# Two reorderings in the first stage of a graph-network kernel: sum matmuls between the score matmuls, and running means ahead of the attention rows in the last steps

## The chip, the cores and the metric

The kernel runs on one core of a Trainium2 chip. The metric is device microseconds (us) of one execution, the median of several runs. A core has five engines that run at the same time and wait for one another through semaphores: TensorE (PE in the profile, with its weight loads as PEld), VectorE (DVE), ScalarE (ACT), GpSimd (POOL) and SyncE (SP, which here only issues DMAs). The kernel gives each engine a list of its own, and a wait in that list holds up all that stands behind it.

## The reference, cut to what matters

Two graph layers work on 100,000 nodes of 64 features and 50,000 edges that are sorted by destination. The first layer is an attention layer with batch norms and a feed-forward block, and its attention is what the change touches:

```
h     = relu(layernorm(x))
xl, xr = h @ W_l + b_l, h @ W_r + b_r          # 4 heads of 64
score = einsum(leaky_relu(xl[src] + xr[dst]), att)
alpha = softmax of score over the edges of one dst
x2    = segment_sum(alpha * xl[src], dst).mean(heads) + bias
h     = batch_norm(h + x2); h = batch_norm(h + relu(h@W1+b1)@W2+b2)
x     = x + h
```

The second layer gathers again by `src` and `dst` and sums gated messages. The batch norm needs sums and sums of squares over all nodes, so the first stage also adds up, for the rows that attention alters, what attention changes in them.

## The kernel before

The kernel has a few stages, each closed by a barrier of all engines. The first one is the subject. It first streams all nodes through a layer norm (98 tiles of 1024 rows), then it works on edges, in 98 units of 512 (four groups of 128). GpSimd gathers the raw rows of both ends of every edge with indirect DMAs during both parts (line 462, eight a unit); when it is through with the gathers, it scatters finished attention rows of the first 46 units into `z_rows` (line 472, four a unit). The scatters of the other 52 units are left to the next stage.

The edge part is a hand-made software pipeline of 115 steps (98 units plus a depth of 17). In step `base` each engine works on several units at once, each a number of steps behind: `t.has(lag, EU)` says whether unit `base - lag` exists. The lags that matter are READY = 4 (turn the rows, project them, score them), SPREAD = 15 (spread the softmax weights over the feature partitions, form the running weighted mean), SPREAD + 1 = 16 (project the mean to the 64 attention outputs, form the rows that replace the nodes' rows) and SPREAD + 2 = 17 (the sum matmuls). Every seventh step closes a batch of seven units, whose softmax denominators are carried from edge to edge by scans; the steps 0 to 3 after that have extra small operations on VectorE, ScalarE and TensorE. I call these batch steps by their phase 0 to 3, and the other three of seven plain steps.

The order of work on each engine in a step, as far as the change goes:

- TensorE: the spread (line 529), the turn (536, 540), the attention matmuls into `pA` (553), the four sum matmuls into one row of PSUM bank 2 (561), the projection (576), the linear part of the score (582, which needs only the turned rows `HT`), a wait for ScalarE's relu, and the relu part of the score (586). The turn, projection and scores exist only while READY has units left.
- VectorE: the layer norm's row sums, `pr` (823: spread weights times rows), the attention rows `AB` (829, from `pA`), `Z` (838), `ZH` (866), a running mean (scan, 773), `QD` (874), a second running mean (773), the layer norm's scale (372).
- ScalarE: the copies of the turned rows (658 to 660), `keep` (670: one minus the weight, which the scans need), the relu (675), the store of `Z` to `o_rows` (689).

The waits that tie these together: a scan needs both `keep` pieces; the next spread needs both scans (it overwrites `pB`); `AB` needs the attention matmuls of the unit before; the projection needs all three copies of ScalarE; the relu part of the score needs both relus.

From step 102 on (98 + READY) no unit is left to score. Steps 102 to 112 are the drain: spread, `pr`, `keep`, scans, attention matmuls, rows and sums only. Steps 102 to 105 are at the same time the batch steps 0 to 3 of the last batch.

Of the kernel before, what the change touches and what calls it, by code (L numbers as in the profile page):

```python
# [34 lines left out]
GROUPS = 4  # L35
# [47 lines left out]
def await_unit(eng, sem, turn, lag, per=1):  # L83

    eng.wait_ge(sem, (turn.unit(lag) + 1) * per)
# [26 lines left out]
def build(nc, a, out):  # L112
# [4 lines left out]
    EU = EP // UNIT  # L117
# [24 lines left out]
    with ExitStack() as top:  # L142
# [20 lines left out]
        sum_edges = ps[2][0:1, 0:2 * D]  # L163
# [9 lines left out]
        with ExitStack() as c:  # L173
# [24 lines left out]
            READY = 4  # L198
            FIRST = READY + BU
            SPREAD = FIRST + 4  # L200
# [4 lines left out]
            ends = sb(c, "ends", [P, EC])  # L205
# [54 lines left out]
            ABQD = sb(c, "ABQD", [P, RING, GROUPS, 2, D])  # L260
# [60 lines left out]
            qd_ready = sem(c, "qd_ready")  # L321
            z_summed = sem(c, "z_summed")
# [21 lines left out]
            def batch(t, phase):  # L344
                i = t.base - FIRST - phase
                return i // BU if i >= 0 and i % BU == 0 and i // BU < NB else None
# [140 lines left out]
            def _(eng):  # L487
# [13 lines left out]
                for k in range(2):  # L501
                    mm = eng.transpose(pT[0][:, k * P:k * P + P], wlr[:, k * P:k * P + P], ident[:, :])
# [4 lines left out]
                for k in range(2):  # L507
                    mm = eng.matmul(pT[1][D:D + HEADS, HEADS:HEADS + 1], att_lin[:, k], bsum[:, k:k + 1],
                                    start=(k == 0), stop=(k == 1))
# [9 lines left out]
                def carry_matmul(carry):  # L519
                    return eng.matmul(pP, ends_from[:, :], carry, start=True, stop=True)  # L520

                def edges(t):
                    if t.has(SPREAD, EU):
                        u = t.unit(SPREAD)
                        b, n = u // BU, u % BU
                        eng.wait_ge(b_ready, b + 1)
                        await_free(eng, gm_ready, t, SPREAD, 1, 2)
                        for k in range(2):
                            eng.matmul(pB[k][:, :], seld[32 * k:32 * k + 32, n], B[32 * k:32 * k + 32, b % 2],
                                       start=True, stop=True).then_inc(share_spread, 1)  # L530
                    if t.has(READY, EU):
                        s = t.slot(READY, GHELD)
                        await_unit(eng, e_.h_ready, t, READY)
                        await_free(eng, relu_ready, t, READY, 1, 2)
                        for g in range(GROUPS):
                            mm = eng.transpose(pT[0][:, g * P:g * P + P],
                                               G[:, s, 1 + 2 * g:3 + 2 * g].rearrange("p s d -> p (s d)"),
                                               ident[:, :])
                        for g in range(GROUPS):
                            mm = eng.transpose(pT[1][:, g * P:g * P + P],  # L540
                                               G[:, s, 2 * g:2 + 2 * g].rearrange("p s d -> p (s d)"),
                                               ident[:, :])
                        mm.then_inc(turned, 1)
                    b = batch(t, 3)
                    if b is not None:
                        eng.wait_ge(carry_d_ready, b + 1)
                        carry_matmul(CD[:, b * BU:b * BU + BU]).then_inc(carry_d_out, 1)
                    if t.has(SPREAD + 1, EU):
                        await_unit(eng, gm_ready, t, SPREAD + 1, 2)
                        await_free(eng, ab_ready, t, SPREAD + 1, 1)  # L550
                        for g in range(GROUPS):
                            for k in range(2):
                                mm = eng.matmul(pA[:, g * D:g * D + D],  # L553
                                                GM[:, t.slot(SPREAD + 1), k, g * P:g * P + P],
                                                wfq[:, k, :], start=(k == 0), stop=(k == 1))
                        mm.then_inc(att_out, 1)
                    if t.has(SPREAD + 2, EU):
                        u, s = t.unit(SPREAD + 2), t.slot(SPREAD + 2)
                        await_unit(eng, qd_ready, t, SPREAD + 2)
                        for g in range(GROUPS):  # L560
                            mm = eng.matmul(sum_edges, ends[:, u * GROUPS + g:u * GROUPS + g + 1],
                                            ABQD[:, s, g].rearrange("p k d -> p (k d)"),
                                            start=(u == 0 and g == 0), stop=False, skip_group_check=True)
                        mm.then_inc(z_summed, 1)
                    b = batch(t, 0)
                    if b is not None:
                        eng.wait_ge(row_m_ready, b + 1)
                        if b > 0:
                            eng.wait_ge(carry_d_ready, b)
                        ends_matmul(ROW[:, 0], BU).then_inc(ends_m_out, 1)  # L570
                    if t.has(READY, EU):
                        u = t.unit(READY)
                        b, n = u // BU, u % BU
                        await_unit(eng, turned_taken, t, READY, 3)
                        for k in range(2):
                            eng.matmul(pT[k][:, :], wlr[:, k * P:k * P + P], HT[:, t.slot(READY, 2)],  # L576
                                       start=True, stop=True).then_inc(pre_ready, 1)
                        if n == 0 and b > 0:
                            eng.wait_ge(score_taken, b)
                        last = n == BU - 1 or u == EU - 1  # L580
                        for k in range(2):
                            eng.matmul(pS[32 * k:32 * k + 32, :], linb[:, n, k], HT[:, t.slot(READY, 2)],
                                       start=(n == 0), stop=False, skip_group_check=True)
                        await_unit(eng, relu_ready, t, READY, 2)
                        for k in range(2):
                            mm = eng.matmul(pS[32 * k:32 * k + 32, :], attb[:, n, k], lk(t, k),
                                            start=False, stop=last, skip_group_check=True)
                        mm.then_inc(score_ready, 1)
                    b = batch(t, 0)
                    if b is not None:  # L590
                        eng.wait_ge(carry_m_ready, b + 1)
                        if b > 0:
                            eng.wait_ge(din_ready, b)
                        carry_matmul(CM[:, b * BU:b * BU + BU]).then_inc(carry_m_out, 1)
                    b = batch(t, 2)
                    if b is not None:
                        eng.wait_ge(row_d_ready, b + 1)
                        ends_matmul(ROW[:, :, :].rearrange("p i n -> p (i n)"), 2 * BU).then_inc(ends_d_out, 1)
# [103 lines left out]
            def _(eng):  # L702
# [75 lines left out]
                def edges(t):  # L778
# [39 lines left out]
                    if t.has(SPREAD, EU):  # L818
                        await_unit(eng, turned_taken, t, SPREAD, 3)
                        await_unit(eng, share_spread, t, SPREAD, 2)  # L820
                        await_free(eng, gm_ready, t, SPREAD, 2, 2)
                        for k in range(2):
                            eng.tensor_tensor(pr(t, k), pB[k][:, :], HH[:, t.slot(SPREAD, HELD)],
                                              ALU.mult).then_inc(pr_ready, 1)
                    if t.has(SPREAD + 1, EU):
                        s = t.slot(SPREAD + 1)
                        await_unit(eng, att_out, t, SPREAD + 1)
                        await_free(eng, z_summed, t, SPREAD + 1)
                        eng.tensor_tensor(AB[:, s], pA[:, 0:GROUPS * D].rearrange("p (g d) -> p g d", g=GROUPS),
                                          cb[:, :].unsqueeze(1).to_broadcast([P, GROUPS, D]),  # L830
                                          ALU.add).then_inc(ab_ready, 1)
# [30 lines left out]
                    if t.has(SPREAD + 1, EU):  # L862
# [3 lines left out]
                        eng.tensor_tensor(ZH[:, t.slot(SPREAD + 1, 2)], Z[:, s],  # L866
                                          G[:, t.slot(SPREAD + 1, GHELD), 2:2 * GROUPS + 1:2, :],
                                          ALU.add).then_inc(zh_ready, 1)
                    if t.has(SPREAD, EU):
                        running_mean(t, 0)  # L870
                    if t.has(SPREAD + 1, EU):
                        s = t.slot(SPREAD + 1)
                        await_unit(eng, zh_ready, t, SPREAD + 1)
                        eng.tensor_tensor(QD[:, s], ZH[:, t.slot(SPREAD + 1, 2)], AB[:, s], ALU.mult
                                          ).then_inc(qd_ready, 1)
                    if t.has(SPREAD, EU):
                        running_mean(t, 1)
                    b = batch(t, 0)
                    if b is not None:
# [931 lines left out]
```

## Time and profile before

| | |
|---|---|
| median of 3 runs | 3472.88 us (3470.78 to 3476.72) |
| the profiled execution | 3487.94 us, span 3486.2 us |
| busy share of the span | TensorE 81%, VectorE 80%, GpSimd 62%, ScalarE 49% |
| mean granted clock of TensorE | 0.896 |

The span is the time from the first to the last instruction of the profiled execution; its start is zero in all rows. The first stage ends at about 1383 us. The clock column of a row (PEclk) is a share of TensorE's full 2.4 GHz; 0.5 is its lower level, 1.2 GHz. In a timeline row, the bracket at the end gives the idle time of the engine ahead of the instruction and the instruction that ended it.

### The profile page before, as it was taken

The page shows a single profiled execution, that of the slowest core. Times are in us where ns is not written, and L with a number is a line of the kernel's source. Part 1 is how long each engine was busy: PE and PEld are TensorE (multiplying, and loading weights), DVE is VectorE, ACT ScalarE, POOL GpSimd, SP SyncE. Part 2 cuts the span into 40 slices and gives each one's busy share as a digit, 9 for nine tenths or more (in the row PEclk, how much of TensorE's full clock was granted, in tenths as well). Part 3 has the DMA queues.
Part 4 walks back from the last instruction along what each step waited for, and adds up shares of the span by engine and source line. Part 5 has one row for each costly group of instructions (what it writes and reads, how often), then busy time and mean ns, then how long its engine had stood idle before and what let it go on. Part 6 is the DMA issues. An engine that isn't in the chain of part 4 may idle for free. (4 is left out here: it accounts for less than half of the span.)

```text
span 3486.2 us, 49454 instructions
## 1 busy us (share of the span) xinstructions
PE 2828.0 (81%) x13076; PEld 1422.2 (41%) x13076; DVE 2771.5 (80%) x4488; ACT 1694.3 (49%) x3638; POOL 2150.9 (62%) x1964
## 2 busy tenths in 40 slices
PE   5776899999899876996899997666666388888887
PEld 0002344444444444442344442444443245545454
DVE  8994788888889874564456665999998499999996
ACT  5664555555555531442455553333333266666664
POOL 6777777777777773777000001888888775655555
PEclk9999999999999975998899998788887689898988
DMA  7884333333333221643333333666666344444442
GB/s 223 247 250 123 82 88 91 91 88 88 90 88 91 82 58 52 196 131 87 100 110 110 110 109 97 194 202 200 200 199 191 98 143 134 139 139 132 141 134 78
DMA packets 351673, 453.83 MB, mean 130 GB/s; under 512 B 84215, under 2 KB 185318, under 8 KB 351466
## 3 DMA queue, kind: packets, MB, share of 16 engines
q10 hardware_dynamic: 166014, 258.72, 23.3%
q1 hardware_dynamic: 122732, 133.74, 12.2%
q0 software_dynamic: 62720, 58.88, 8.3%
q8 instruction: 97, 1.59, 0.2%
q14 instruction: 110, 0.90, 0.1%
HBM read 287.97 MB, written 168.59 MB: 131 GB/s over the span
## 5 line engine op out<-in xcount | busy, mean ns | idle before, releaser
L462 POOL DMA_INDIRECT Gr<-in_x,gidx x784 | 835.7, 1066 | 257.8 <-issue 231.7
L1418 POOL DMA_INDIRECT Gr<-y_rows,gidx x392 | 496.3, 1266 | 614.0 <-DMA gidx<-in_src_groups 494.9
L1429 POOL DMA_INDIRECT out_rows<-Oe,sidx x392 | 425.7, 1086 | 276.2 <-ACT Oe L1493 181.4
L1111 ACT ACTIVATE R<-ps,b1c 128x512 f32<-128x512 f32 x294 | 202.2, 690 | 348.6 <-PE ps L1222 333.1
L1222 PE MATMUL ps<-XT,w 64*128 64x512 f32 x1176 | 293.8, 618 | 0.0
L1211 PE MATMUL ps<-R,w 128*64 128x512 f32 x1176 | 286.2, 607 | 1.2 <-ACT R L1111 0.7
L1160 DVE TENSOR_SCALAR R<-ps,b1c 128x512 f32<-128x512 f32 x294 | 220.6, 751 | 81.6 <-PE ps L1222 76.4
L1074 POOL DMA_INDIRECT z_rows<-late,late_idx x208 | 202.7, 974 | 115.2 <-issue 65.9
L773 DVE TENSOR_TENSOR_SCAN GM<-ps,GM,X_nodes 128x512 f32<-128x512 f32 x194 | 247.5, 1276 | 1.0 <-ACT ps L670 0.4
L472 POOL DMA_INDIRECT z_rows<-Os,oidx x184 | 190.3, 1034 | 63.6 <-issue 53.4
L553 PE MATMUL ps<-wfq,GM 128*128 128x64 f32 x1568 | 223.1, 304 | 2.3 <-DVE GM L773 2.3
L553 PEld LDWEIGHTS ps<-wfq,GM 128*128 128x128 f32 x1568 | 217.0, 222 | 17.4 <-issue 14.3
L576 PE MATMUL ps<-HT,wlr 128*128 128x512 f32 x392 | 205.1, 648 | 19.6 <-ACT HH L660 19.6
L1702 PE MATMUL ps<-wo,HD 128*128 128x64 f32 x784 | 164.2, 293 | 62.9 <-DVE AG L1657 62.9
L1713 PE MATMUL ps<-HS,wv 128*64 128x512 f32 x196 | 131.5, 759 | 85.0 <-ACT HS L1480 85.0
L1680 PE MATMUL ps<-bh,ones 128*128 128x512 f32 x196 | 142.1, 814 | 70.6 <-ACT HT_s L1467 70.6
L675 ACT ACTIVATE hn<-ps,bsum 128x512 f32<-128x512 f32 x196 | 124.1, 684 | 149.4 <-PE ps L576 149.2
L658 ACT ACTIVATE HT<-ps 128x512 f32<-128x512 f32 x98 | 58.5, 597 | 274.5 <-PE ps L540 272.5
L1519 ACT ACTIVATE EX<-ps,bt 64x512 f32<-64x512 f32 x98 | 66.9, 683 | 246.4 <-PE ps L1716 244.3
L1467 ACT ACTIVATE HT_s<-ps 128x512 f32<-128x512 f32 x98 | 58.5, 597 | 257.2 <-PE ps L1691 257.2
L1222 PEld LDWEIGHTS ps<-XT,w 64*128 64x128 f32 x1176 | 101.7, 187 | 189.1 <-issue 189.1
L493 PE MATMUL ps<-hn,ones 128*1 128x512 f32 x196 | 101.6, 600 | 95.1 <-ACT hh L620 95.1
(226 smaller groups left out, 6700.3 us busy)
## 6 DMA issues: line engine op xcount, KB each, us to landing
X_nodes<-in_x ACTq DMA_DIRECT2D x196, 256.0 KB, 3.1
X_edges<-x_ends ACTq DMA_DIRECT2D x196, 256.0 KB, 2.7
z_rows<-hn ACTq DMA_DIRECT2D x98, 256.0 KB, 2.1
x_ends<-Gr SPq DMA_DIRECT2D x98, 256.0 KB, 2.1
Zt<-z_rows SPq DMA_DIRECT2D x98, 256.0 KB
y_rows<-Y SPq DMA_DIRECT2D x98, 256.0 KB
Y_nodes<-y_rows ACTq DMA_DIRECT2D x98, 256.0 KB, 3.2
out_rows<-On ACTq DMA_DIRECT2D x98, 256.0 KB
```

Of the source, the lines that this page charges most:

```text
L462: eng.indirect_dma_start(out=Gr[:, t.slot(), 2 * g + side, :], out_offset=None, in_=a["x"], in_offset=bass.IndirectOffsetOnAxis(ap=gidx[:, ...
L472: eng.indirect_dma_start(out=z_rows, out_offset=bass.IndirectOffsetOnAxis(ap=oidx[:, t.slot(), g:g + 1], axis=0), in_=Os[:, t.slot(), g, : ...
L553: mm = eng.matmul(pA[:, g * D:g * D + D], GM[:, t.slot(SPREAD + 1), k, g * P:g * P + P], wfq[:, k, :], start=(k == 0), stop=(k == 1))
L576: eng.matmul(pT[k][:, :], wlr[:, k * P:k * P + P], HT[:, t.slot(READY, 2)], start=True, stop=True).then_inc(pre_ready, 1)
L773: eng.tensor_tensor_scan(GM[:, s, k], pB[k][:, :], pr(t, k), 0.0 if t.first(SPREAD) else GM[:, (s - 1) % RING, k, UNIT - 1:UNIT], ALU.mult ...
L1074: eng.indirect_dma_start(out=z_rows, out_offset=bass.IndirectOffsetOnAxis(ap=late_idx[:, u, g:g + 1], axis=0), in_=late[:, u, g * D:g * D ...
L1111: eng.activation(R[:, t.slot(1, 2), 0, k], pH[2 * k][:, :], ACT.Relu, bias=b1c[:, k:k + 1]).then_inc(relu_a, 1)
L1160: eng.tensor_scalar(R[:, t.slot(1, 2), 1, k], pH[2 * k + 1][:, :], b1c[:, k:k + 1], 0.0, ALU.add, ALU.max).then_inc(relu_v, 1)
L1211: mm = eng.matmul(o[q * D:q * D + D, :], w2[:, k, :], R[:, t.slot(2, 2), q, k], start=(k == 0), stop=(k == 1))
L1222: eng.matmul(pH[2 * k + q][:, :], w1[q * D:q * D + D, k * P:k * P + P], XT[q * D:q * D + D, t.slot(1)], start=True, stop=True).then_inc(hi ...
L1418: eng.indirect_dma_start(out=Gr[:, i % RING, g, :], out_offset=None, in_=y_rows, in_offset=bass.IndirectOffsetOnAxis(ap=gidx[:, EU - 1 - i ...
L1429: eng.indirect_dma_start(out=out, out_offset=bass.IndirectOffsetOnAxis(ap=sidx[:, i, g:g + 1], axis=0), in_=Oe[:, i % RING, g, :], in_offs ...
```

## The change

On TensorE the sum matmuls move from behind the attention matmuls to a place between the linear and the relu part of the score (a new function `sums(t)`); where nothing is scored any more, they stand behind the batch's small matmul of phase 0. On VectorE, from step 102 on, both running means stand right behind `pr`, ahead of `AB`, `Z`, `ZH` and `QD`; before step 102 nothing changes there. Nothing is added or removed.

```diff
+                def sums(t):
+                    if t.has(SPREAD + 2, EU):
+                        u, s = t.unit(SPREAD + 2), t.slot(SPREAD + 2)
+                        await_unit(eng, qd_ready, t, SPREAD + 2)
+                        for g in range(GROUPS):
+                            mm = eng.matmul(sum_edges, ends[:, u * GROUPS + g:u * GROUPS + g + 1],
+                                            ABQD[:, s, g].rearrange("p k d -> p (k d)"),
+                                            start=(u == 0 and g == 0), stop=False, skip_group_check=True)
+                        mm.then_inc(z_summed, 1)
...
                         mm.then_inc(att_out, 1)
-                    if t.has(SPREAD + 2, EU):
-                        u, s = t.unit(SPREAD + 2), t.slot(SPREAD + 2)
-                        await_unit(eng, qd_ready, t, SPREAD + 2)
-                        for g in range(GROUPS):
-                            mm = eng.matmul(sum_edges, ends[:, u * GROUPS + g:u * GROUPS + g + 1],
-                                            ABQD[:, s, g].rearrange("p k d -> p (k d)"),
-                                            start=(u == 0 and g == 0), stop=False, skip_group_check=True)
-                        mm.then_inc(z_summed, 1)
                     b = batch(t, 0)
...
                             eng.matmul(pS[32 * k:32 * k + 32, :], linb[:, n, k], HT[:, t.slot(READY, 2)],
                                        start=(n == 0), stop=False, skip_group_check=True)
+                        sums(t)
                         await_unit(eng, relu_ready, t, READY, 2)
...
                         mm.then_inc(score_ready, 1)
+                    else:
+                        sums(t)
...
                                               ALU.mult).then_inc(pr_ready, 1)
+                        if t.base >= EU + READY:
+                            running_mean(t, 0)
+                            running_mean(t, 1)
                     if t.has(SPREAD + 1, EU):
...
-                    if t.has(SPREAD, EU):
+                    if t.has(SPREAD, EU) and t.base < EU + READY:
                         running_mean(t, 0)
...
-                    if t.has(SPREAD, EU):
+                    if t.has(SPREAD, EU) and t.base < EU + READY:
                         running_mean(t, 1)
```

## Rows read from the trace of the kernel before

**Rows 1.** Busy time by engine in stretches of the first stage; PEclk, DMA share, GB/s.

```profile
740.00:920.00 180.00, 166.00 (x903) 87.38 (x902) 159.79 (x265) 100.56 (x195) 140.37 (x131) 0.98 0.33 90
1262.70:1305.70 43.00, 27.36 (x122) 18.01 (x120) 29.92 (x51) 8.07 (x12) 33.10 (x33) 0.57 0.21 57
1305.70:1382.00 76.30, 59.03 (x228) 38.99 (x228) 38.68 (x60) 8.15 (x14) 32.38 (x33) 0.51 0.12 36
```

**Rows 2.** Timeline at the end of the first stage: start, duration, engine, line.

```profile
1378.76 3.19 PE L561 MATMUL ps<-ABQD,ends 128*1 128x128 f32 x16
1383.36 0.25 SPq L1015 DMA_DIRECT2D vec<-in_L_gnn_gamma  x1
```

**Rows 3.** Timeline of GpSimd: its last scatter of the stage.

```profile
1346.86 0.97 POOL L472 DMA_INDIRECT z_rows<-Os,oidx  x1 [0.30 <-issue]
```

**Rows 4.** Timeline: a unit's last scatter, and the load that waits for its landing.

```profile
1326.03 0.97 POOL L472 DMA_INDIRECT z_rows<-Os,oidx  x1 [0.31 <-issue]
...
1328.25 0.33 SPq L441 DMA_DIRECT2D Os<-o_rows  x1
```

**Rows 5.** Timeline of one plain step, to the next step's spread.

```profile
546.14 1.90 PE L553 MATMUL ps<-wfq,GM 128*128 128x64 f32 x16
...
547.44 0.59 ACT L660 ACTIVATE HH<-ps 64x512 f32<-64x512 f32 x1
547.97 1.03 PE L561 MATMUL ps<-ABQD,ends 128*1 128x128 f32 x8
...
548.08 0.42 DVE L829 TENSOR_TENSOR ABQD<-ps,cb 128x256 f32<-128x256 f32 x1 [1.38 <-PE ps L553]
...
548.93 1.98 PE L576 MATMUL ps<-HT,wlr 128*128 128x512 f32 x4
...
551.32 1.27 DVE L773 TENSOR_TENSOR_SCAN GM<-ps,GM,X_nodes 128x512 f32<-128x512 f32 x1
...
552.27 1.05 PE L586 MATMUL ps<-hn,attb 128*32 128x512 f32 x4 [0.37 <-ACT hn L675]
...
553.26 1.13 PE L529 MATMUL ps<-B,seld 32*128 32x512 f32 x4
```

**Rows 6.** Timeline of TensorE where phase 2 of a batch begins.

```profile
572.58 1.13 PE L529 MATMUL ps<-B,seld 32*128 32x512 f32 x4 [0.72 <-DVE GM L773]
...
575.55 3.47 PE L553 MATMUL ps<-wfq,GM 128*128 128x64 f32 x16
...
583.48 1.05 PE L582 MATMUL ps<-HT,linb 128*32 128x512 f32 x4
```

**Rows 7.** Timeline of TensorE: the spread that follows phase 3 of the next batch.

```profile
666.05 1.13 PE L529 MATMUL ps<-B,seld 32*128 32x512 f32 x4 [1.17 <-DVE B L905]
```

**Rows 8.** Timeline of one step of the drain.

```profile
1355.42 2.07 PE L529 MATMUL ps<-B,seld 32*128 32x512 f32 x4 [2.43 <-DVE GM L773]
...
1357.42 3.67 PE L553 MATMUL ps<-wfq,GM 128*128 128x64 f32 x16
1357.60 1.29 DVE L823 TENSOR_TENSOR X_nodes<-ps,HH 128x512 f32<-128x512 f32 x2 [2.32 <-issue]
1358.32 1.18 ACT L670 ACTIVATE ps<-ps 128x512 f32<-128x512 f32 x2 [8.73 <-DVE X_nodes L823]
...
1361.03 1.86 PE L561 MATMUL ps<-ABQD,ends 128*1 128x128 f32 x8
1361.14 0.43 DVE L829 TENSOR_TENSOR ABQD<-ps,cb 128x256 f32<-128x256 f32 x1 [2.25 <-PE ps L553]
...
1363.91 1.28 DVE L773 TENSOR_TENSOR_SCAN GM<-ps,GM,X_nodes 128x512 f32<-128x512 f32 x1
...
1365.33 2.08 PE L529 MATMUL ps<-B,seld 32*128 32x512 f32 x4 [2.44 <-DVE GM L773]
```

**Rows 9.** Busy time of GpSimd's scatters in two stretches; PEclk, DMA share, GB/s.

```profile
1100.00:1262.00 162.00, 124.24 (x119) 0.96 0.29 79
1262.00:1348.00 86.00, 66.02 (x66) 0.54 0.19 53
```

## The prediction, as it was put on record

> **What bounds the kernel now.** I read the page's table of slices first: the low stretch of TensorE's clock and of DMA traffic between about 1260 and 1385 us lies at the end of the first stage. Then I took the busy table by stretches of that stage [rows 1]. In the middle of the edge part (740 to 920) TensorE is busy 166 of 180 us and VectorE 160 of 180 at clock 0.98: a dense stretch that TensorE leads. From 1262.7 on, the drain, VectorE is down to 30 of 43 and 39 of 76 us and the clock to 0.57 and 0.51, although TensorE is still busy 59 of 76 us: it works at its lower level, 1.2 GHz, and waits. Neither engine is full there, so a chain of dependencies sets the pace. The stage ends with the sum matmuls at 1378.76 + 3.19 = 1381.95, and the next stage's first DMA is issued at 1383.36, 1.41 us later [rows 2].
>
> The timeline of GpSimd shows what would end the stage if that chain were shorter. Its last scatter runs from 1346.86 to 1347.83 [rows 3]. How long one takes to land can be read where a load waits for it: scatter issued until 1327.00, load at 1328.25, so 1.25 us [rows 4]. GpSimd's work has thus landed at 1347.83 + 1.25 = 1349.1, and it rests on its own issue rate, not on the step of the other engines. The chain of TensorE and VectorE can come forward by 1381.95 - 1349.1 = 32.9 us before this floor ends the stage.
>
> **The change part by part.** Nothing is added: the same instructions and DMAs are issued, in another order, and no queue of SP or GpSimd is passed.
>
> *Sum matmuls, steps 17 to 101 (85 steps).* In a plain step [rows 5] TensorE waits 0.37 us for the relu ahead of line 586; everything else is back to back, since attention (546.14), sums (547.97), projection (548.93) follow one another. With the sums gone from their place the projection may start when ScalarE's third copy is done, 547.44 + 0.59 = 548.03, just when the attention matmuls end (546.14 + 1.90 = 548.04). I give that hand-over 0.10 us (a scan's end to the spread that waits for it takes 0.14 in [rows 8]: 1363.91 + 1.28 to 1365.33). The relu then comes 0.8 us earlier, and the sums, 0.96 from start to start, fill all of the 0.37 us wait. Gain in a plain step: 0.37 - 0.10 = 0.27. Is there cover for it? VectorE idles 1.38 us in this step, so it is not next; its second scan ends at 552.59 and the spread came at 553.26, so it may come 0.27 earlier and still find the scan done.
>
> In batch steps I take nothing. At the end of phase 1 TensorE waits 0.72 us for VectorE's scan [rows 6], after phase 3 1.17 us for `B` [rows 7]; in phases 0 and 1 VectorE has the batch's extra work and runs without a gap. A TensorE that is 0.3 us earlier waits 0.3 us longer there. Plain steps among the 85: 37. Sum: 37 x 0.27 = 10.0 us. Bounds: nothing, and 85 x 0.37 = 31 us.
>
> *Running means, steps 102 to 112.* One step of the drain now [rows 8]: spread 1355.42, `pr` 1357.60, `keep` done 1358.32 + 1.18 = 1359.50, attention matmuls 1357.42 to about 1361.03, then `AB`, `Z`, `ZH`, a scan, `QD`, a scan that ends at 1365.19, next spread 1365.33. Period 9.91 us; the scans wait behind `AB`, and `AB` behind the attention matmuls, though neither scan needs them. In the new order the first scan needs `keep` and so starts at about 1359.6 (the wait for `keep`, hidden so far, is now on the path); two scans at 1.28 end at 1362.2, and the spread could follow at 1362.3, 6.9 us after the last. What is late next is TensorE: at its lower clock its spread, attention and sums take 1355.42 to 1362.89, less an overlap of 0.07, 7.4 us a step with no wait left. At the full clock the same take 1.13 + 1.90 + 1.03 = 4.06 [rows 5], and VectorE is the bound: from `pr` to `keep` 1.90, hand-over 0.1, two scans 2.56, four attention rows one after another at 0.46 (the 0.43 of `AB` and a short hand-over) 1.84, together 6.4.
>
> So 7.4 or 6.4. The row for 7.4: over 76 us the clock stayed at 0.51 with TensorE busy 77% of them [rows 1]. The row for 6.4: after a wait at 572.58 the clock is at its lower level (an attention group at 575.55 takes 3.47), TensorE then works without a pause, and by 583.48 the score's matmuls take their 1.05 again [rows 6]; a queue without gaps is just what the new order makes, until the full clock opens gaps again. The Trainium skill, "TensorE: Matmul & The Clock Gate", Part 1 (What's actually happening), says that the lower clock is the default and that sustained work releases it; by it the sum would use 6.4 for most steps. The trace agrees in the batch steps; no row shows a dense drain.
>
> The seven steps 106 to 112 gain 7 x (9.91 - 7.4) = 17.6 or 7 x 3.5 = 24.6 us. In the four batch steps of the drain VectorE carries the batch's work between the same waits, and ScalarE's exponential stands ahead of `keep`; the order trades 1 us later in phase 0 (the carry scan now comes behind all of the rows) for 1 to 1.5 us in each of the next three. I take 2.5 us; bounds 0 and 4 x 2.5 = 10. The last attention and sums keep their length at the lower clock and lose about 2 us at the full one. Sum of the drain: 20.1 or 29.1 us.
>
> *The end of the stage.* Chain: 1381.95 - 10.0 - 20.1 = 1351.9, or - 29.1 = 1342.9; GpSimd: 1349.1. With a mixed clock the chain ends near 1347 and GpSimd's scatters decide. Gain 32.9 us if GpSimd decides, 30.0 in the slower case; I take 32. Later stages start earlier and are otherwise as before.
>
> Profiled: 3487.94 - 32 = 3455.9 us, span about 3454. That execution is 0.4% above the median of 3472.88; a gain of 32 scaled by that is still 32. Forecast 3472.9 - 32 = 3440.9 us.
>
> **The rivals.**
>
> *GpSimd's floor moves back.* GpSimd's scatters took 124.24 / 119 = 1.044 us while VectorE was dense and 66.02 / 66 = 1.000 in the drain [rows 9]. If the drain becomes as dense, its 66 scatters cost 66 x 0.044 = 2.9 us more, the floor is 1352.0, gain 30.0, 3442.9. It decides only if the chain is shorter than that. The Trainium skill, "SBUF — State Buffer", section "SBUF: two separate sides", speaks against the change in this way: a VectorE instruction with two SBUF inputs and a GpSimd instruction that reads SBUF lock each other out, and `Z`, `ZH` and `QD` have two such inputs. The trace agrees in the sign, by 0.044 us a scatter.
>
> *The chain stays the bound.* The sums gain nothing in the steady steps (the projection waits for ScalarE, or VectorE takes the time back) and the drain stays at 7.4: end 1381.95 - 20.1 = 1361.9, gain 20, 3452.9. For it: VectorE is busy 89% in the middle [rows 1]. Against it: the 1.38 us of idle in every plain step [rows 5]. If the exposed `keep` also grows, gain 16.
>
> *The reordering does not do what it says:* `AB` and the scans meet the same wait by another way, and the sums displace a wait that comes back ahead of the projection. Gain under 7 us, 3466 to 3480. Against it: no instruction moved needs anything that comes later than in its old place.
>
> *Slower: the clock in the batch steps.* TensorE pools its idle time ahead of phase 2, where it already falls to the lower level in some batches [rows 6]. If it fell for longer, a plain step at 1.2 GHz would cost about 8 us more: spread, attention and sums go from 4.06 to 7.6 [rows 8], so 8.73 of work in a 9.10 us step becomes about 16.5. Four such steps among the 85 eat the 32 us, and five make the kernel slower by over 0.2%: about 3480 us. Against it: clock 0.98 in the middle with those waits already there.
>
> **How the numbers follow.** The forecast, a stage end between 1348 and 1354 by GpSimd or the chain, including the moved floor: 0.64 (3438 to 3446). The chain stays the bound: 0.19 (3446 to 3457). Gain over 35 us, through the clock of a later stage: 0.05 (3432 to 3438). No effect: 0.06. Slower: 0.06. The range takes in the bounds of the drain: low 3434, high 3457; it leaves out the last two and a little. A measurement of this kernel tells about 0.2%, 7 us, from no change (the runs before span 6 us). Faster by more: 0.64 + 0.19 + 0.05 = 0.88; same 0.06; slower 0.06.
>
> **What would show it.** In a plain step, no idle ahead of line 586, a step of 8.8 instead of 9.10 us, and the idle ahead of the phase 2 spread above 0.72. In the drain, both scans ahead of line 829, a spread every 6.4 to 7.4 us, and a clock above 0.51. At the end, GpSimd's last scatter still at 1347.8 and the next stage's first DMA within 3 us of it. Wrong would be: a new wait ahead of line 576 as long as the one removed, scans that wait for ScalarE, a last scatter that moves by more than 3 us, or a stage end above 1357.

## The result and the profile after

The changed kernel takes 3468.09 us (median of 20 runs, 3462.94 to 3482.92), the kernel before, run beside it, 3478.05 us (20 runs, 3469.20 to 3495.36). The ratio is 0.9974, interval 0.9961 to 0.9986: about 9 us faster, where 32 were forecast, and outside the range. The profiled execution took 3479.84 us (span 3478.1 us, mean granted clock 0.881, before 0.896).

Three times divide the first stage: the spread of step 102, where the drain begins, the end of the last sums, where it ends, and the next stage's first DMA.

| us | before | after | moved |
|---|---|---|---|
| spread of step 102 | 1262.74 | 1278.01 | +15.3 |
| length of the drain | 119.2 | 98.4 | -20.8 |
| next stage's first DMA | 1383.36 | 1377.84 | -5.5 |

The drain gave about what was forecast (20.1). The 85 steps ahead of it, forecast 10 us shorter, became 12.4 us longer: of the 15.3, 2.9 lie ahead of step 17, the first one with sums, which begins at 397.53 for 394.65. The busy table by stretches of the changed kernel shows it (stretch, length, then busy us and count of PE, PEld, DVE, ACT and POOL, then granted clock, DMA share, GB/s); its first row answers to the first of [rows 1].

```profile
740.00:920.00 180.00, 158.28 (x869) 91.74 (x870) 154.33 (x255) 97.98 (x190) 140.39 (x131) 0.90 0.31 89
1100.00:1262.00 162.00, 141.82 (x742) 82.48 (x740) 135.20 (x224) 83.42 (x160) 123.34 (x116) 0.85 0.29 80
1317.30:1376.40 59.10, 59.00 (x228) 38.95 (x228) 39.09 (x60) 8.15 (x14) 26.33 (x27) 0.50 0.14 42
```

In the middle, TensorE is less busy (158 of 180 us, before 166) and still at a lower clock: 0.90 for 0.98. The reader can see both halves of this in the steps themselves. The rest of the span, behind the stage, is 2.6 us shorter, which can't be told from chance: in the nine kernels of this document it runs from 2091 to 2103 us.

**A plain step**, timeline of TensorE, and two rows of VectorE, of the changed kernel (start, us, engine, line, operation, tiles, shape, count, idle before and its releaser); it answers to [rows 5].

```profile
754.39 0.61 PE L563 MATMUL ps<-wfq,GM 128*128 128x64 f32 x4
755.03 0.42 DVE L837 TENSOR_TENSOR ABQD<-ps,cb 128x256 f32<-128x256 f32 x1 [1.10 <-PE ps L563]
755.04 1.98 PE L578 MATMUL ps<-HT,wlr 128*128 128x512 f32 x4
756.96 0.62 PE L584 MATMUL ps<-HT,linb 128*32 128x512 f32 x2
756.97 0.71 PE L527 MATMUL ps<-ABQD,ends 128*1 128x128 f32 x5
757.41 0.60 PE L584 MATMUL ps<-HT,linb 128*32 128x512 f32 x2
757.51 0.49 PE L527 MATMUL ps<-ABQD,ends 128*1 128x128 f32 x3
758.28 1.27 DVE L778 TENSOR_TENSOR_SCAN GM<-ps,GM,X_nodes 128x512 f32<-128x512 f32 x1
758.38 1.05 PE L589 MATMUL ps<-hn,attb 128*32 128x512 f32 x4 [0.37 <-ACT hn L680]
759.70 1.13 PE L539 MATMUL ps<-B,seld 32*128 32x512 f32 x4 [0.27 <-DVE GM L778]
```

The sums (L527) do not follow the linear score (L584): the two start 0.01 us apart and run side by side, 1.04 us for both from 756.96 to 758.00. So the sums take no time, and the wait for the relu stays at 0.37 us. The step is 8.60 us for 9.10, a gain of 0.50 and not 0.27. The new wait at its end, 0.27 us for the scan, says what bounds it now: the loop from the spread over attention, `AB` and the two scans to the next spread. It could be read before: in [rows 5] the second scan ends at 552.59 and the spread comes at 553.26, 0.67 us later where the hand-over takes 0.14, so the loop had 0.53 us to give, and gave 0.50.

**Batch steps.** TensorE in the phases 0 to 2 of one batch of the changed kernel, then the spread behind a phase 3; they answer to [rows 6] and [rows 7].

```profile
777.58 0.28 PE L520 MATMUL ps<-CM,ends_from 4*64 4x7 f32 x2 [0.93 <-DVE CM L891]
...
787.75 1.13 PE L539 MATMUL ps<-B,seld 32*128 32x512 f32 x4 [1.65 <-DVE GM L778]
789.78 1.12 PE L546 MATMUL ps<-ident,G 128*128 128x128 f32 x4 [0.90 <-DVE G L372]
...
791.55 3.52 PE L563 MATMUL ps<-wfq,GM 128*128 128x64 f32 x16
```

```profile
594.56 2.08 PE L539 MATMUL ps<-B,seld 32*128 32x512 f32 x4 [2.28 <-DVE B L913]
...
598.33 3.52 PE L563 MATMUL ps<-wfq,GM 128*128 128x64 f32 x16
601.63 3.51 PE L578 MATMUL ps<-HT,wlr 128*128 128x512 f32 x4
605.07 0.62 PE L584 MATMUL ps<-HT,linb 128*32 128x512 f32 x2
```

VectorE sets the length of phases 0 to 3; at the full clock these steps are as long as before (9.46, 9.97, 11.92 and 10.75 us; before 9.43, 9.90, 11.92, 10.75). What TensorE saves there comes back as waits: 0.93 us ahead of the carry (no wait before), 1.65 ahead of the spread of phase 2 (0.72), 2.28 ahead of the one behind phase 3 (1.17). After the long waits TensorE goes on at its lower level, 1.2 GHz: an attention group takes 3.52 us for 1.90, a projection 3.51 for 1.98, until the score's matmuls are back at their usual time.

I counted the steps 18 to 101 whose attention group is slow, with what each is longer than the full-clock step of its phase. A step with a slow group is 1 to 5 us longer.

| slow steps of 12 | before | after |
|---|---|---|
| phase 2 | 5 (+9 us) | 9 (+14 us) |
| phase 3 | 4 (+13 us) | 3 (+7 us) |
| phase 4 | 1 (+5 us) | 9 (+35 us) |
| sum | 10 (+27 us) | 21 (+57 us) |

The falls cost 30 us more than before. From step 19 on the plain steps give 36 x 0.50 = 18.0, phases 0 and 1 take back 12 x (0.03 + 0.07) = 1.2, and step 19 itself begins 2.7 us later (413.18, then 415.92), which comes from ahead of step 17: -18.0 + 1.2 + 30 + 2.7 = +15.9, measured +15.3.

**The drain**, one step of the changed kernel; it answers to [rows 8].

```profile
1354.26 2.08 PE L539 MATMUL ps<-B,seld 32*128 32x512 f32 x4
...
1356.27 3.68 PE L563 MATMUL ps<-wfq,GM 128*128 128x64 f32 x16
1356.47 1.29 DVE L828 TENSOR_TENSOR X_nodes<-ps,HH 128x512 f32<-128x512 f32 x2 [1.26 <-PE ps L539]
1357.19 1.18 ACT L675 ACTIVATE ps<-ps 128x512 f32<-128x512 f32 x2 [6.23 <-DVE X_nodes L828]
...
1358.46 2.46 DVE L778 TENSOR_TENSOR_SCAN GM<-ps,GM,X_nodes 128x512 f32<-128x512 f32 x2 [0.70 <-DVE X_nodes L828]
1359.88 1.86 PE L527 MATMUL ps<-ABQD,ends 128*1 128x128 f32 x8
1360.84 0.40 DVE L837 TENSOR_TENSOR ABQD<-ps,cb 128x256 f32<-128x256 f32 x1
...
1361.67 1.22 PE L539 MATMUL ps<-B,seld 32*128 32x512 f32 x2
```

Both scans stand ahead of `AB`, wait 0.70 us for `keep` (released at 1358.37, though the row names `pr`), and end at 1360.92, 0.75 us ahead of the next spread. TensorE has no idle time, 7.41 us a step: from 1317.30 to 1376.40 it is busy 59.00 of 59.10 us, at a clock of 0.50.

**The end of the stage**, which answers to [rows 2] and [rows 3]: the next stage follows 1.42 us after the sums (1372.68 + 3.74 = 1376.42), as before, and GpSimd is through 25 us earlier, though 3.7 us later than before.

```profile
1350.59 0.97 POOL L472 DMA_INDIRECT z_rows<-Os,oidx  x1 [0.30 <-issue]
...
1372.68 3.74 PE L527 MATMUL ps<-ABQD,ends 128*1 128x128 f32 x16
...
1377.84 0.25 SPq L1023 DMA_DIRECT2D vec<-in_L_gnn_gamma  x1
```

### The profile page after: what moved, and what is told of

The parts are those of the page before. It is cut to its first block and busy times, and to the rows that moved or that the text cites. A ratio compares the mean times of both kernels' runs of the same rounds, so it can differ in the third digit from the quotient of the medians.

```text
span 3478.1 us, 49454 instructions
## 1 busy us (share of the span) xinstructions
PE 2805.5 (81%) x13076; PEld 1449.9 (42%) x13076; DVE 2770.3 (80%) x4488; ACT 1693.0 (49%) x3638; POOL 2154.2 (62%) x1964
## 5 line engine op out<-in xcount | busy, mean ns | idle before, releaser
L578 PE MATMUL ps<-HT,wlr 128*128 128x512 f32 x392 | 234.4, 729 | 21.6 <-ACT HH L665 19.6
L563 PEld LDWEIGHTS ps<-wfq,GM 128*128 128x128 f32 x1568 | 235.4, 238 | 15.0 <-issue 14.7
L563 PE MATMUL ps<-wfq,GM 128*128 128x64 f32 x1568 | 241.0, 320 | 0.0
```

Of the source, the lines that this page charges most:

```text
L563: mm = eng.matmul(pA[:, g * D:g * D + D], GM[:, t.slot(SPREAD + 1), k, g * P:g * P + P], wfq[:, k, :], start=(k == 0), stop=(k == 1))
```

## The experiments

All ratios are against the kernel before, run on the same chip in the same rounds. The theory from the comparison: the sums' move shortens the plain steps but makes TensorE wait longer in the batch steps, and the clock falls there take back more than the plain steps give; the drain's move is a gain by itself. The rival: the sums' move costs nothing, and the gain went elsewhere (GpSimd, later stages).

**e1: the sums moved, VectorE's order as before.**

```diff
-                        if t.base >= EU + READY:
-                            running_mean(t, 0)
-                            running_mean(t, 1)
...
-                    if t.has(SPREAD, EU) and t.base < EU + READY:
+                    if t.has(SPREAD, EU):
                         running_mean(t, 0)
```

> Only the sum matmuls move; the running means stay where they were before. Clock theory (the moved sums make plain steps 0.5 us shorter, but TensorE's idle time pools ahead of phases 2 and 4 and the clock falls there more often): plain steps 8.60 us, the attention group of phase 4 at about 3.5 us in some 9 of 12 batches, the drain at 9.9 us a step, and the kernel 8 to 16 us slower than before, ratio 1.002 to 1.005. Rival (the loss in the steady steps has nothing to do with the sums): plain steps shorter and nothing lost, 12 to 18 us faster, ratio 0.995 to 0.997.

Measured: 3491.26 us, ratio 1.0038 (1.0022 to 1.0054): 13 us slower. Plain steps take 8.60 us, slow groups come in phases 1 to 4 (2, 9, 3 and 8 of 12), step 102 comes at 1273.32, 10.6 later than before. The drain's period is 9.91 as before. Half of the change is a loss.

**e2: VectorE's order in the drain, the sums as before.**

```diff
+                        if t.base >= EU + READY:
+                            running_mean(t, 0)
+                            running_mean(t, 1)
...
-                    if t.has(SPREAD, EU):
+                    if t.has(SPREAD, EU) and t.base < EU + READY:
                         running_mean(t, 0)
```

> Only the running means of the last steps move; the sums stay where they were. Clock theory: the steps up to 101 as before (plain 9.10 us), the drain at 7.41 us a step, stage end near 1362, 18 to 21 us faster than before, ratio 0.994 to 0.995. Rival (the drain's gain is lost behind it): about as the whole change, 6 to 10 us faster, ratio 0.997 to 0.998.

Measured: 3456.48 us, ratio 0.9944 (0.9925 to 0.9962): 19 us faster. Plain steps 9.10, drain 7.41. The two halves add up to 13.2 - 19.4 = -6.2 us; the whole change measured -9, interval -14 to -5.

**e3: the change, and dummy matmuls in the waits of phases 2 and 4.** If the waits let the clock fall, matmuls without a purpose that stand ahead of the wait should hold it.

```diff
+                def warm(n):
+                    for _ in range(n):
+                        eng.matmul(pT[1][:, 0:2 * P], ident[:, :], wlr[:, :], start=True, stop=True)
...
+                        steady = BU + FIRST <= t.base < EU + READY
+                        if steady and batch(t, 2) is not None:
+                            warm(3)
+                        if steady and batch(t, 4) is not None:
+                            warm(4)
...
+                        if t.base >= BU + FIRST and batch(t, 2) is not None:
+                            warm(1)
```

> The whole change, and in phases 2 and 4 of steps 18 to 101 TensorE runs dummy matmuls while it waits (3 ahead of the spread and 1 ahead of the turn in phase 2, 4 ahead of the spread in phase 4, about 0.48 us each at the full clock, into a bank that the turn overwrites). Clock theory: the attention group stays at 1.90 us in phase 4 and mostly in phase 2, phase 4 takes 8.6 us instead of 12.4, and the stage ends where GpSimd's scatters end it, 1350 to 1356: 20 to 28 us faster than the changed kernel, ratio to before 0.989 to 0.993. Rival (VectorE's extra work sets the batch steps, the clock costs nothing): no faster than the changed kernel, or slower by up to the 46 us of added matmuls.

Measured: 3471.19 us, ratio 0.9991 (0.9977 to 1.0004), no gain over the change. The two phases kept the full clock in all 12 batches (8.59 us in phase 4, 11.4 to 11.9 in phase 2), but the falls went to the next waits: phase 1, behind the carry's 0.94 us, in 9 of 12 batches, and phase 3 in 5. The timeline of TensorE shows a slow group in phase 1 and the fast one of phase 2 after it.

```profile
776.34 0.28 PE L520 MATMUL ps<-CM,ends_from 4*64 4x7 f32 x2 [0.94 <-DVE CM L902]
...
779.86 3.51 PE L574 MATMUL ps<-wfq,GM 128*128 128x64 f32 x16
...
793.19 1.90 PE L574 MATMUL ps<-wfq,GM 128*128 128x64 f32 x16
```

So the place of a fall follows the waits, but the price of one phase can't be read by holding that phase alone.

**e4: the sums of all units but the first go to the columns that the linear score uses** (one row of another bank; these sums are left out of the batch norm). It asks whether the columns are why sums and score overlap.

```diff
-                            mm = eng.matmul(sum_edges, ends[:, u * GROUPS + g:u * GROUPS + g + 1],
+                            mm = eng.matmul(sum_edges if u == 0 else ps[6][96:97, 0:2 * D], ends[:, u * GROUPS + g:u * GROUPS + g + 1],
...
-                                            start=(u == 0 and g == 0), stop=False, skip_group_check=True)
+                                            start=(u < 2 and g == 0), stop=False, skip_group_check=True)
```

> The whole change, but the sums of all units but the first go to partition 96 of another bank, which is a column group that the linear score matmuls use too (these sums are left out of the batch norm). Theory that the moved sums cost nothing because they run beside the linear matmuls in a free column group: linear and sums now one after the other, 2.0 instead of 1.1 us, no 0.37 us wait ahead of the relu part, a plain step of 8.7 to 8.9 us. Rival (the sums are hidden by the wait alone): 8.60 us and the wait of 0.37 us as in the changed kernel.

Measured: 3476.86 us, ratio 1.0003 (0.9988 to 1.0017). Timeline of TensorE in a plain step, with two rows of VectorE:

```profile
757.07 1.13 PE L539 MATMUL ps<-B,seld 32*128 32x512 f32 x4
...
761.00 0.42 DVE L837 TENSOR_TENSOR ABQD<-ps,cb 128x256 f32<-128x256 f32 x1 [1.38 <-PE ps L563]
...
762.92 1.05 PE L584 MATMUL ps<-HT,linb 128*32 128x512 f32 x4
763.81 0.71 PE L527 MATMUL ps<-ABQD,ends 128*1 128x128 f32 x5
764.24 1.28 DVE L778 TENSOR_TENSOR_SCAN GM<-ps,GM,X_nodes 128x512 f32<-128x512 f32 x1
764.34 0.62 PE L589 MATMUL ps<-hn,attb 128*32 128x512 f32 x1
764.35 0.49 PE L527 MATMUL ps<-ABQD,ends 128*1 128x128 f32 x3
764.68 1.02 PE L589 MATMUL ps<-hn,attb 128*32 128x512 f32 x3
765.66 1.13 PE L539 MATMUL ps<-B,seld 32*128 32x512 f32 x4
```

The sums now come behind the linear score and fill the relu wait, which is gone, as the prediction had pictured it. Yet the plain step keeps its length: spread to `AB` 3.93 us (757.07 to 761.00), `AB` to the next spread 4.66 (761.00 to 765.66, 0.14 behind the scan's end at 765.52), together 8.59. In the changed kernel the second part is 4.67 (755.03 to 759.70). The loop over `AB` and the scans is the same with or without the overlap; TensorE, which now has no wait, is just full beside it. So the gain of 0.50 does not need the overlap. And the 0.37 us wait for the relu in every step is not what lets the clock fall: without it, the attention group is slow in 12 of 12 in phase 2 and 9 of 12 in phase 4.

**e5: e3, and dummies in the remaining waits of the batch steps** (ahead of the carry in phase 0, beside the sums and ahead of the small matmul in phase 2).

```diff
+                def warm_beside(n):
+                    for _ in range(n):
+                        eng.matmul(ps[2][32:64, 0:448], ident[:, 0:32],
+                                   attb[:, :, :, :].rearrange("p n k d -> p (n k d)"), start=True, stop=True,
+                                   skip_group_check=True)
...
                         sums(t)
+                        if t.base >= BU + FIRST and batch(t, 2) is not None:
+                            warm_beside(2)
...
+                        if BU + FIRST <= t.base < EU + READY:
+                            warm(2)
                         eng.wait_ge(carry_m_ready, b + 1)
...
+                        if BU + FIRST <= t.base < EU + READY:
+                            warm(2)
                         eng.wait_ge(row_d_ready, b + 1)
```

> The whole change with dummy matmuls in every long wait of TensorE's batch steps: as in the run before in phases 2 and 4, and now also 2 ahead of phase 0's carry, 2 narrow ones beside the sums of phase 2 and 2 ahead of the denominators' matmul of phase 2. Theory (the clock falls because TensorE waits; in the run before it only fell elsewhere, in phases 1 and 3): the attention group at 1.90 us in nearly all steps, granted clock in the middle of the stage above 0.96, seven steps in 68 to 69 us instead of 73, first drain step 25 to 40 us earlier than in the changed kernel, the stage ended by GpSimd's scatters near 1350 to 1362: ratio to before 0.988 to 0.994. Rival (the clock falls once a batch whatever fills the waits): still about one fall a batch, ratio 0.997 to 1.001.

Measured: 3465.63 us, ratio 0.9963 (0.9951 to 0.9975). The busy table by stretches shows the clock at 1.00 all the way:

```profile
740.00:920.00 180.00, 167.48 (x985) 94.70 (x984) 165.32 (x277) 103.23 (x197) 141.30 (x128) 1.00 0.33 89
1100.00:1219.00 119.00, 110.30 (x649) 62.45 (x645) 105.39 (x174) 66.32 (x126) 85.99 (x80) 1.00 0.29 79
```

No attention group in steps 18 to 101 is slow, and step 102 comes at 1219.26, 58.8 us earlier than after the change: the 57 us of excess counted there. That is the clock theory, shown. But the kernel gains only some 2 to 4 us over the change, within the intervals of both, and less than was expected. The timeline of the stage's end says why:

```profile
1314.74 2.60 PE L527 MATMUL ps<-ABQD,ends 128*1 128x128 f32 x12
...
1360.00 0.97 POOL L472 DMA_INDIRECT z_rows<-Os,oidx  x1 [0.30 <-issue]
1370.32 0.25 SPq L1046 DMA_DIRECT2D vec<-in_L_gnn_gamma  x1
1370.37 0.68 DVE L958 TENSOR_REDUCE st<-ps 1x64 f32<-1x512 f32 x1 [54.52 <-PEq L159]
```

The sums end at 1317.3, and VectorE then stands idle for 54.5 us until GpSimd has let the stage end. Its last scatter is issued at 1360.97, 9.4 us later than in the changed kernel (its gathers too ended later, at 1106.2 for 1095.7), and the next stage's DMA follows 9.35 us after it.

**e6: e2, and two dummies behind the sums of each drain step up to 112.** The drain's clock is the question.

```diff
+                        if EU + READY <= t.base < EU + SPREAD:
+                            warm(2)
```

> Only the running means move, and in steps 102 to 112 TensorE runs two dummy matmuls of 256 columns behind the sums (about 1.9 us at the lower clock, 0.96 at the full one). If the clock can come back in the drain: its steps take 6.4 to 6.8 us instead of 7.41, stage end 5 to 7 us earlier than with the running means alone, ratio to before 0.992 to 0.994. Rival (the clock stays at its lower level whatever TensorE runs there): steps of 9.3 us, stage end some 17 us later, ratio 0.998 to 1.000.

Measured: 3460.33 us, ratio 0.9948 (0.9931 to 0.9964), as e2. The timeline of TensorE:

```profile
1315.81 1.13 PE L533 MATMUL ps<-B,seld 32*128 32x512 f32 x4 [0.77 <-DVE GM L779]
1316.87 2.00 PE L557 MATMUL ps<-wfq,GM 128*128 128x64 f32 x16
1318.80 1.03 PE L565 MATMUL ps<-ABQD,ends 128*1 128x128 f32 x8
1319.76 1.13 PE L524 MATMUL ps<-wlr,ident 128*128 128x256 f32 x4
1321.86 1.13 PE L533 MATMUL ps<-B,seld 32*128 32x512 f32 x4 [0.97 <-DVE GM L779]
```

With 1.13 us of dummies more in each step the drain runs mostly at the full clock (0.89 from 1305 to 1350), and at 6.05 us here (5.85 to 7.85 in steps 106 to 111; the longest has a slow group), with waits for the scans between. From step 102 to the last sums it takes 88.3 us, 9.9 less than in e2. The kernel got nothing of that: step 102 lay 9.3 us later than in e2's profile, although the two kernels are the same up to there, and the last scatter, issued at 1348.67, held the next stage to 1358.04.

**e7: e2, and dummies in the old waits of the batch steps** (phases 2 and 4 as in e3 with other counts, and ahead of the small matmul in phase 2).

```diff
+                        if steady and batch(t, 2) is not None:
+                            warm(1)
+                        if steady and batch(t, 4) is not None:
+                            warm(2)
...
+                        if t.base >= BU + FIRST and batch(t, 2) is not None:
+                            warm(2)
                         await_unit(eng, e_.h_ready, t, READY)
...
+                        if BU + FIRST <= t.base < EU + READY:
+                            warm(3)
                         eng.wait_ge(row_d_ready, b + 1)
```

> Only the running means move, the sums stay in their old place, and TensorE runs dummy matmuls in the batch waits that were there before too: one ahead of the spread and two ahead of the turn in phase 2, three ahead of the denominators' matmul, two ahead of the spread in phase 4. Theory: phases 2 and 3 keep the full clock (11.9 and 10.75 us instead of up to 13.4 and 15.4), first drain step 10 to 25 us earlier, the stage ended by GpSimd near 1347 to 1350; the gain over the running means alone is 5 to 12 us, ratio to before 0.990 to 0.993. Rival (clock falls are not caused by these waits): ratio as with the running means alone, 0.994 to 0.996, or worse.

Measured: 3453.06 us, ratio 0.9926 (0.9908 to 0.9944), 24 to 26 us faster than before and the lowest ratio of all. It beats the changed kernel; e2's interval overlaps with its own. No attention group in steps 18 to 101 is slow, the clock is 1.00 from 560 to 1219, and step 102 comes at 1236.32, 26.4 us earlier than before, which is the 27 us of falls that the kernel before already had. The timeline of the end:

```profile
1330.98 3.45 PE L572 MATMUL ps<-ABQD,ends 128*1 128x128 f32 x16
...
1349.00 0.97 POOL L472 DMA_INDIRECT z_rows<-Os,oidx  x1 [0.30 <-issue]
1359.34 0.25 SPq L1031 DMA_DIRECT2D vec<-in_L_gnn_gamma  x1
```

The sums end at 1334.4, the last scatter is issued at 1349.97, the next stage begins 9.37 us later. Of the 47 us that its chain is shorter than before, 24 reach the stage's end.

## Why the prediction was wrong

*The step that failed* is "In batch steps I take nothing", with the rival "Slower: the clock in the batch steps" put at a chance of 0.06. The mechanism of that rival is what happened: TensorE pooled its saved time ahead of phases 2 and 4, and the falls rose from 10 to 21 steps, 30 us, three times the 10 us that the plain steps were to give. I dismissed it by the mean clock of 0.98 in the middle; but a mean over 180 us hides falls that were there already and cost 27 us by e7. The prediction did read one such fall in [rows 6], and with it that waits let the clock go, and then took longer waits as free. Its price was also off: about 8 us for a plain step at the lower level, where the 21 slow steps cost 2.7 us each (57 / 21), since the clock came back within the step. By that price, 18.0 us of gain needs 7 more falls, and 11 came. Each count is from one execution, and they scatter: with the old order of the sums e2 and e6 have 8 falls each (21 and 30 us), with the new one e1 has 22 (55 us) and e4 21 (62 us). The two orders stay well apart. The Trainium skill, "TensorE: Matmul & The Clock Gate", Part 1 (A second HAM failure mode: psum-queue depth-cycling), tells of a kernel in which short idle times between groups of matmuls make the clock go to and fro, paid in throughput. The trace agrees, with 21 slow groups and the 58.8 us that e5 got back.

*The plain step* was mis-sized: 0.50 us for 0.27. The wait for the relu was to be filled; it stayed at 0.37 us, because the sums run beside the linear score. The hand-over to the projection (`HH` done 754.99, projection 755.04) was 0.05 for 0.10. What bounds the step is the loop over `AB` and the scans, whose 0.53 us of slack the prediction had before it and did not take as the limit; even with the wait filled (e4) the step is 8.59. The Trainium skill, "TensorE: Matmul & The Clock Gate", Part 3 (Packing small matmuls — row/col tiling), says that matmuls in different tiles of the array can run at the same time. The trace agrees: 1.04 us for both, and about 1.9 in e4, where they share columns (762.92 to 764.84).

*The drain* came out near the case with the lower clock: 20.1 forecast, 20.8 measured, period 7.41 for 7.4, TensorE the bound. The scans now wait 0.70 us for `keep`, but end 0.75 us ahead of the next spread, so `keep` does not set the pace. The four batch steps gave 3.8 us where 2.5 were taken, and not in the forecast shape: steps 102 to 105 moved by +0.9, -3.8, +0.6 and -1.4. The clock above 0.51 that the prediction gave as a sign did not come. The rule of the Trainium skill, "TensorE: Matmul & The Clock Gate", Part 1 (What's actually happening), that sustained work releases the clock, which the prediction weighed for 6.4 us, differs from the trace here: from 1317.30 to 1376.40 TensorE never waits, and the clock is 0.50; the measurement decides. With the dummies of e6 it was released, and the step was 6.05, near the 6.4 of that case.

*The end of the stage* left out a term. The forecast put the next stage 1.25 + 1.41 = 2.66 us after GpSimd's last scatter; e5, e6 and e7, where GpSimd ends the stage, show 9.35 to 9.37. The rest is in an instruction that the busy times and timelines leave out, a `DRAIN` of GpSimd at the stage's barrier. The view of that line (ns: shortest, median, longest; then first and last start in us), of the kernel before and of e5:

```profile
L173 POOLq DRAIN  x1: 6605/6605/6605, 1349.2 to 1349.2; - x1
```

```profile
L173 POOLq DRAIN  x1: 6605/6605/6605, 1362.3 to 1362.3; - x1
```

In e5 it starts 1.38 us after the last scatter's issue ends, takes 6.61 us, and the next stage's DMA follows 1.37 us behind it: 9.36 together. So 1.25 and 1.41 were near, and the 6.61 between them was put at nothing. It takes the same 6.605 us in all nine kernels; in the kernel before it was over at 1355.8 and hidden by the longer chain. The floor there was thus 1347.83 + 9.37 = 1357.2, so the most that any shorter chain could give was 26 us and not 33, and e7 got 24.

The last scatter also moved, by +3.7 us after the change. That this is the change's doing is not shown: in the kernels without dummies ahead of the drain it ends between 1345.6 (e2) and 1351.6, and e4, with the new order of the sums, has it at 1346.7, earlier than before. So the rival "GpSimd's floor moves back" came near in size (2.9) without its cause being shown; in the dense drain a scatter took 26.33 / 27 = 0.98 us, not longer than the 1.000 of [rows 9]. The 13 us of e5 and e3 lie outside that spread, and there "it rests on its own issue rate" fell.

## What to carry to other kernels

Time that a busy engine saves in a step whose length another engine sets is not nothing: it turns into idle time in that step, and on TensorE that idle time can cost more than the step that gained. Before such a change, list single matmul groups by duration in the steps that wait, rather than the mean clock of a long stretch, and price the falls that are there already. A floor is priced by everything that its engine still runs up to the barrier, also what the busy times leave out: the 6.6 us here were in the trace of the kernel before, hidden behind a longer chain.

## What the runs showed of the hardware beyond that

- In e3 the clock falls that were held off at some waits turned up at others: they left phases 2 and 4 and came in phase 1 (9 of 12) behind a wait of 0.94 us, where the changed kernel has a wait of 0.93 and no slow group, and e1 two.
- TensorE kept its lower level for 59 us without a single wait (busy 59.00 of 59.10 us, clock 0.50; in e5 from 1260 to 1317 busy 56.90 of 57 us, clock 0.50), and in e6 two dummies more in each step (1.13 us of the 6.05) brought the full level back, even though TensorE then waited 0.97 us in it.
- Sums of one output row and score matmuls with 32 output rows overlap almost fully in different columns of one bank (1.04 us for both), and not in the same columns (1.92 us in e4).
- GpSimd's gathers and scatters ended later where TensorE had dummies in the changed order (scatters at 1361.3 in e3 and 1361.0 in e5, 1346.7 to 1351.6 without them); in e7, with the sums in their old place, they did not (1350.0). Why is open.
- A `DRAIN` of GpSimd at the end of this stage took 6.605 us in each of the nine kernels, and it starts only behind the last scatter.
